# The rotation of the queries moved from two engines to GpSimd, in a decoder layer with a new order of work

## The edit

GpSimd now does the whole rotation of the queries from qb: cosine product, two sine products, sum. ScalarE's copy into qb frees the queries' bank. VectorE's two fused operations and its addition are gone, and so are the tables cosq (ScalarE) and bqw (VectorE) and their semaphores. The times of all steps are new, so every engine's order of work changes, and with it the banks that items take. TIMES, BEGIN and PACE are cut here to a few entries of each side.

```diff
-        w:wq A46.561 V66.138  w:wo A31.013 V58.895  w:fb V68.303  w:bias P33.829 V68.922  w:bs A27.275
+        w:wq A56.92  V69.671  w:wo A39.25  V52.253  w:fb V33.947  w:bias P31.025 V42.071
-        x1T P61.154 A63.367 V64.124 | xb G94.638 | q P65.455 A68.29 | rotq G75.078 V69.043 | qa V70.519
-        qp A73.128 V73.693 | qput S49.801 | qget S58.963""",
+        x1T P61.425 A62.902 V63.944 | xb G93.971 | q P65.305 A67.401 | rotq G79.494 | qp A73.113 V74.651
+        qput S47.766 | qget S49.369""",
...
-           "down": ("DVE", "down"), ..., "q": ("DVE", "rotq"),
+           "down": ("DVE", "down"), ..., "q": ("ACT", "q"),
...
             def rotq(g):                                    # GpSimd
-                pool.wait_ge(*qb_s.at(g))
-                if g >= 1:
-                    pool.wait_ge(*qr_s.at(g - 1))
+                pool.wait_ge(*ringA.emptied(g, "q"))
+                if g == 0:
+                    pool.wait_ge(turn_s, 1)
                 else:
-                    pool.wait_ge(turn_s, 1)
+                    pool.wait_ge(*qparts.at(g - 1))
+                    pool.wait_ge(*qh_s.at(g - 1))
+                pool.tensor_tensor(qt1[:, :, :], qb[:, :, :], cosT, ALU.mult)
                 for e in range(2):
                     ins = pool.tensor_tensor(qt2[:, e, :], qb[:, 1 - e, :], sinT[:, e, :], ALU.mult)
-                ins.then_inc(qs_s.sem, 1)
+                own.settle(ins)
+                pool.tensor_tensor(qt1[:, :, :], qt1[:, :, :], qt2[:, :, :], ALU.add).then_inc(qr_s.sem, 1)
...
-            def query_cosines(g):                           # ScalarE
-                act.wait_ge(turn_s, 1)
-                act.activation(flat(cosq), flat(turn[:, 0]), ACT.Copy, scale=2.0 ** -8).then_inc(cosq_s, 1)
...
             def queries(g):                                 # ScalarE
...
-                ins.then_inc(qb_s.sem, 1)
+                ins.then_inc(ringA.free_sem(g, "q"), 1)
...
             def query_biases(g):                            # VectorE
                 dve.wait_ge(bcol_s, 1)
                 dve.wait_ge(wsc_s, 2)
-                dve.tensor_scalar(bqw[:, :], bcol[:, 2:4], wsc[:, 0, 1:2], None, ALU.mult)
                 dve.tensor_scalar(bqs, bcol[:, 2:4], pre[:, 1:2], None, ALU.mult).then_inc(bs_s, 1)
...
-            def rotq(g):                                    # VectorE
-                dve.wait_ge(*qb_s.at(g))
-                if g == 0:
-                    dve.wait_ge(cosq_s, 1)
-                else:
-                    dve.wait_ge(*qh_s.at(g - 1))
-                for e in range(2):
-                    ins = dve.scalar_tensor_tensor(qt1[:, e, :], bankA[ringA.slot(g, "q")][:, e * T:(e + 1) * T],
-                                                   bqw[:, e:e + 1], cosq[:, e, :], ALU.add, ALU.mult)
-                ins.then_inc(ringA.free_sem(g, "q"), 1)
-
-            def rotated(g):
-                dve.wait_ge(*ringA.emptied(g, "q"))
-                dve.wait_ge(*qs_s.at(g))
-                dve.tensor_tensor(qt1[:, :, :], qt1[:, :, :], qt2[:, :, :], ALU.add).then_inc(qr_s.sem, 1)
```

More of the change, by code:

```diff
@@ L69 @@
     "weights": """
[L70 to L80, removed]
@@ L81 @@
-        w:bs A27.275 | w:tab V42.848 | w:wk A36.828 V43.641 | w:wq A46.561 V66.138
-        w:wv A38.424 V37.349 | w:wo A31.013 V58.895""",
-    "recurrent": """
[L84 to L90, removed]
+        w:s V-290.436 P6.498 | w:m V-285.257 A-110.604 P11.696 | w:a V-158.68 | w:iv V2.182
@@ new lines @@
+        w:g1 A-96.547 P15.09 | w:g2 V-2.008 A13.595 P15.27 | w:gate V20.773 | w:down G23.193
+        w:bv P30.206 A29.921 | w:bias P31.025 V42.071 | w:h0 P82.497 | w:h1 P59.352 | w:h2 P35.082
+        w:h3 P37.224 | w:h4 P29.057 | w:h5 P65.61 | w:h6 P81.149 | w:h7 P44.416 | w:h8 P44.829
+        w:h9 P55.537 | w:h10 P92.253 | w:h11 P37.641 | w:h12 P40.752 | w:h13 P38.479 | w:h14 P31.138
+        w:h15 P109.005 | w:h16 P40.519 | w:h17 P49.353 | w:h18 P49.768 | w:h19 P78.305 | w:h20 P75.003
+        w:h21 P65.112 | w:h22 P39.323 | w:h23 P45.636 | w:h24 P35.276 | w:h25 P77.218 | w:h26 P50.637
@@ new lines @@
+        w:h27 P68.176 | w:h28 P51.358 | w:h29 P41.783 | w:h30 P44.715 | w:h31 P36.1
+        w:mask V34.054 S32.694 P38.426 | w:sgn V3.353 | w:k0 V43.749 | w:k2 V21.939 | w:k1.0 A33.845
+        w:k1.1 A64.808 | w:k1.2 A83.001 | w:k1.3 A94.655 | w:rope G12.827 P26.746 A25.851
+        w:bqk P28.349 A25.981 | w:sq A16.762 P21.065 V29.395 G30.697 | w:fl V30.555 | w:fb V33.947
+        w:tab V39.88 | w:wk A33.916 V41.643 | w:wq A56.92 V69.671 | w:wv A44.655 V49.351
+        w:wo A39.25 V52.253""",
@@ new lines @@
+    "recurrent": """
+        loadx S37.944 | scale A5.888 G0.491 V-2.84 | stat1 G17.256 | round V12.063 | xqT P13.823 A15.402
+        iv0 P17.855 A20.512 V21.554 | iv1 P23.357 A25.8 V26.28 | a P16.785 A18.978 | aT P22.612 A25.673
+        sq A26.151 | ivT P26.096 V29.749 | cum V30.428 | recur V31.172 | rec P34.757 A33.938 V37.676
+        max2 V37.692 | stat2 G39.004 | round2 V38.731 | rqT P39.62 A42.31 | gate0 P41.87 A43.327 V45.638
+        gate1 P43.023 A44.899 V46.394 | stat3 G59.464 | round3 V47.556 | sqT P50.616 A52.534
+        down P54.83 V54.93 | bn V56.719 G69.427 | x1 V61.185""",
@@ L91 @@
     "keys": """
-        loadc S8.333 | kT P40.097 A43.281 | v P51.546 A52.956 | rotk G50.234 | kp A49.973 G59.859
-        kput S25.139 | kget S49.148""",
+        loadc S13.503 | kT P40.185 A41.515 | v P50.836 A52.612 | rotk G51.985 | kp A50.135 G61.096
+        kput S36.017 | kget S37.888""",
     "context": """
-        cn A17.026 P20.556 V22.485 G29.98 | cs A26.695 V28.36 | cg G41.162""",
+        cn A18.424 P19.76 V20.399 G32.661 | cs A25.268 V30.3 | cg G38.699""",
     "queries": """
-        x1T P61.154 A63.367 V64.124 | xb G94.638 | q P65.455 A68.29 | rotq G75.078 V69.043 | qa V70.519
@@ L98 @@
-        qp A73.128 V73.693 | qput S49.801 | qget S58.963""",
+        x1T P61.425 A62.902 V63.944 | xb G93.971 | q P65.305 A67.401 | rotq G79.494 | qp A73.113 V74.651
+        qput S47.766 | qget S49.369""",
     "scores": """
-        score0 P88.994 V92.486 | score1 P90.08 V93.793 | score2 P92.136 V95.096 | score3 P93.693 V97.221
-        score4 P100.1 V102.012 | score5 P100.41 V103.437 | score6 P104.903 V107.14
-        score7 P105.453 V109.778 | max P111.415 A111.993 V113.455 | maxrow S94.62""",
+        score0 P90.212 V92.544 | score1 P90.969 V94.404 | score2 P92.297 V95.825
@@ L103 @@
+        score3 P93.487 V97.015 | score4 P98.111 V100.476 | score5 P99.629 V102.314
+        score6 P103.61 V105.791 | score7 P103.89 V108.628 | max P110.334 A112.177 V112.916
+        maxrow S92.021""",
     "values": """
-        exp0.0 P114.314 A119.228 | exp0.1 P114.359 A121.896 | pv0 P120.813 | exp1.0 P120.788 A122.915
-        exp1.1 P121.013 A125.062 | pv1 P123.27 A128.527 | exp2.0 P121.059 A125.192
-        exp2.1 P123.351 A127.002 | pv2 P125.256 | exp3.0 P124.295 A127.635 | exp3.1 P125.222 A128.409
@@ L107 @@
-        pv3 P129.378 A135.691 | oTok P132.294 V136.42 | oT P137.549 A138.411 V139.216
-        wo P139.405 V142.533 | bn2 V142.639 G147.525 | x2 V145.022""",
-    "network": """
[L110 to L117, removed]
+        exp0.0 P115.838 A118.354 | exp0.1 P117.396 A119.426 | pv0 P121.642 | exp1.0 P120.794 A119.706
@@ new lines @@
+        exp1.1 P121.745 A120.987 | pv1 P125.314 A127.124 | exp2.0 P121.901 A121.687
+        exp2.1 P125.194 A123.64 | pv2 P126.517 | exp3.0 P125.907 A126.289 | exp3.1 P126.078 A126.613
+        pv3 P129.235 A131.888 | oTok P132.543 V135.888 | oT P136.504 A140.356 V138.307
+        wo P138.615 V139.925 | bn2 V140.856 G149.455 | x2 V144.337""",
+    "network": """
+        x2T P144.857 A146.282 V146.891 | l0_0 P148.76 A150.161 V151.399
+        l0_1 P150.714 A151.849 V153.138 | l0_2 P153.593 A155.419 V155.915
+        l0_3 P153.699 A155.851 V156.054 | l1_0.0 P156.497 | l1_0.1 P156.74 | l1_0.2 P160.58
+        l1_0.3 P161.564 A164.596 V166.011 | l1_1.0 P161.784 | l1_1.1 P165.715 | l1_1.2 P165.899
+        l1_1.3 P166.301 A167.697 V171.179 | l1_2.0 P166.866 | l1_2.1 P170.342 | l1_2.2 P172.085
+        l1_2.3 P174.882 A176.598 V179.736 | l1_3.0 P178.397 | l1_3.1 P180.751 | l1_3.2 P184.006
+        l1_3.3 P184.801 A188.027 V186.817 | l2.0 P190.213 | l2.1 P191.357 | l2.2 P191.847
+        l2.3 P193.971 V196.539 | bn3 V204.432 G219.686 | out A222.438 | store S218.037""",
@@ L121 @@
     "weights": [0],
[L122 to L133, removed]
@@ L134 @@
-    "network": [5.157, 51.796, 100.391, 148.374, 195.302, 243.617, 291.703, 338.823,
-                386.354, 433.629, 482.065, 530.579, 577.752, 626.5, 674.731, 721.1],
+    "recurrent": [3.63, 53.785, 96.065, 143.004, 189.913, 237.627, 284.98, 332.814,
+                  379.782, 427.476, 474.647, 521.098, 568.821, 616.366, 663.341, 711.526],
+    "keys": [-1.976, 24.426, 99.566, 147.888, 196.443, 243.507, 290.669, 338.586,
+             385.795, 434.239, 478.98, 526.788, 574.791, 621.344, 669.464, 717.106],
@@ new lines @@
```

(35 more changed lines are left out.)

## The program it belongs to

```
x = layernorm(x + recurrent(x))

Q = query @ Wq.T + bq              # query is x, 16 heads of 16 channels
K = key   @ Wk.T + bk              # key and value are the context
V = value @ Wv.T + bv
def apply_rope(x, cos, sin):
    x2 = stack([-x[..., 1::2], x[..., 0::2]])   # neighbours exchanged
    return x * cos + x2 * sin
Q, K = apply_rope(Q, cos, sin), apply_rope(K, cos, sin)
attn = softmax(where(mask == 0, lowest, Q @ K.T / sqrt(16)))
x = layernorm(x + (attn @ V) @ Wo.T + bo)
x = layernorm(x + network(x))
```

## Where the time went without the edit

| | |
|---|---|
| median of 3 runs | 838.7 us (838.39 to 839.18) |
| profiled execution | 837.73 us, its span 835.9 us |
| TensorE matmuls busy | 760.5 us, 91% |
| VectorE busy | 648.2 us, 78%, 1286 instructions |
| ScalarE busy | 593.8 us, 71%, 988 instructions |
| GpSimd busy | 320.9 us, 38%, 579 instructions |
| mean granted clock of TensorE | 0.981 |
| sine products of the queries (L749, GpSimd) | 32 of 725 ns |
| copy of the queries (L940, ScalarE) | 32 of 466 ns |
| low part of the queries (L1686, VectorE) | 16 of 692 ns |

### One profiled run, no edit

How to read it: one execution, slowest core, us unless ns; L and a number is a source line. 1 busy time by engine, 2 the same in 40 slices (tenths; PEclk the granted TensorE clock), 3 DMA queues, 4 the chain that set the end, 5 groups by cost and what they waited for, 6 DMA issues and landing times.

```text
span 835.9 us, 18770 instructions
## 1 busy us (share of the span) xinstructions
PE 760.5 (91%) x7149; PEld 549.7 (66%) x7182; DVE 648.2 (78%) x1286; ACT 593.8 (71%) x988; POOL 320.9 (38%) x579
## 2 busy tenths in 40 slices
PE   1598666999999999999999999999999999999996
PEld 0444234768686768676777768686868677776675
DVE  5776869787878889796979797887889697957242
ACT  7756475968778695969597877868695959663622
POOL 7675315244343534452515444342444252320001
PEclk9889789999999999999999999999999999999998
DMA  9001210211202020202011120202120102020000
GB/s 300 17 26 51 58 42 18 58 34 41 65 27 77 27 78 27 77 24 69 25 53 42 44 62 27 77 28 77 27 74 27 56 18 56 20 60 19 12 4 26
DMA packets 53032, 40.73 MB, mean 49 GB/s; under 512 B 7344, under 2 KB 52432, under 8 KB 52944
## 3 DMA queue, kind: packets, MB, share of 16 engines
q1 hardware_dynamic: 52944, 39.53, 16.1%
HBM read 26.66 MB, written 12.59 MB: 47 GB/s over the span
## 4 chain that ended last, share of the span: by engine, by line
PE 52%; ACT 17%; DVE 15%; issue 6%; POOL 1%; ACTq 0%; DVEq 0%; POOLq 0%
PE bankC L1339 15%; ACT pr L986 8%; PE bankC L1355 6%; PE bankC L1323 6%; DVE nmax L1692 4%; PE bankA L1130 4%; PE bankA L1205 4%; PE bankA L1111 3%; PE bankA L1284 3%; PE slotB L1253 3%; PE bankA L1198 3%; PE slotB L1271 2%; ACT L986 2%; PE bankA L1121 1%; ACT h1h L1015 1%
## 5 line engine op out<-in xcount | busy, mean ns | idle before, releaser
L1339 PE MATMUL bankC<-h0h,w 128*128 128x256 f16 x1024 | 232.2, 273 | 0.5 <-DVE h0l L1736 0.5
L1339 PE MATMUL bankC<-h0l,w 128*128 128x256 f16 x1024 | 231.5, 273 | 0.0
L1692 DVE TENSOR_REDUCE nmax<-slotB 128x4 f32<-128x1024 f32 x128 | 152.4, 1211 | 3.6 <-PE slotB L1253 3.1
L986 ACT ACTIVATE pr<-slotB,cscale 128x1024 f32<-128x1024 f32 x128 | 135.4, 1115 | 3.4 <-PE slotB L1271 2.7
L1339 PEld LDWEIGHTS bankC<-h0h,w 128*128 128x128 f16 x1024 | 100.1, 98 | 28.4 <-issue 15.6
L1339 PEld LDWEIGHTS bankC<-h0l,w 128*128 128x128 f16 x1024 | 100.2, 98 | 12.3
L1284 PE MATMUL bankA<-pr,v_aug 128*32 128x256 f32 x1024 | 70.0, 389 | 0.2 <-ACT pr L986 0.2
L1736 DVE SCALAR_TENSOR_TENSOR h1l<-bankC,h1h 128x512 f16<-128x512 f32 x64 | 43.5, 680 | 27.4 <-ACT h1h L1015 27.3
L1323 PE MATMUL bankC<-xh,w 128*128 128x256 f16 x256 | 58.7, 273 | 2.0 <-DVE h0l L1736 1.2
L1015 ACT ACTIVATE h1h<-bankC 128x512 f16<-128x512 f32 x64 | 37.9, 592 | 30.0 <-PE bankC L1339 29.7
L1355 PE MATMUL bankC<-w,h1h 128*128 128x256 f16 x256 | 58.4, 273 | 0.7 <-DVE h1l L1736 0.6
(11 more groups left out here) (266 smaller groups left out, 1796.4 us busy)
## 6 DMA issues: line engine op xcount, KB each, us to landing
x<-in_x SPq DMA_DIRECT2D x16, 256.0 KB, 2.8
cT<-in_ctxT SPq DMA_DIRECT2D x16, 256.0 KB, 3.1
scr<-kpart SPq DMA_DIRECT2D x16, 256.0 KB, 2.3
scr<-qpart SPq DMA_DIRECT2D x16, 256.0 KB, 2.3
k_st<-scr SPq DMA_DIRECT2D x32, 128.0 KB
q_st<-scr SPq DMA_DIRECT2D x32, 128.0 KB, 2.8
out<-x SPq DMA_DIRECT2D x16, 256.0 KB, 2.1
k_st<-scr SPq DMA_DIRECT2D x32, 64.0 KB
```

The costliest lines, as they stand in the source:

```text
L986: act.activation(pr[i % 2][:, c, :, :].rearrange("p h s -> p (h s)"), slotB[ringB.slot(g, name)][:, :], ACT.Exp, scale=cscale[:, g:g + 1])\
L1339: ins = pe.matmul(bankC[ringC.slot(g, name)][:, e * T:(e + 1) * T], w_1[:, i // 2, (2 * m + e) * P:(2 * m + e + 1) * P], (h0h, h0l)[i % 2] ...
L1692: dve.tensor_reduce(nmax[:, 0:H * NT].rearrange("p (a q b n) -> p q n a b", a=2, q=NHG, b=2)[:, hg, n], slotB[ringB.slot(g, name)][:, :].r ...
```

## On the chip

About level: a run takes 0.16% less time than it did.

The changed kernel takes 837.89 us (median of 20 runs, 835.82 to 838.55) against 838.64 us (median of 20 runs, 837.24 to 841.51): ratio 0.9984, 95% interval 0.9977 to 0.9992. By the medians it is faster by 0.75 us, 0.09%; the ratio goes by all runs and not by the two medians, and makes it 0.16%, or 1.3 us.

The account below looks back on a forecast made before the run. TensorE was taken to bound the kernel once groups run interleaved. Gains of 2 us (queries' bank), 0.5 (biases) and 1.6 (VectorE's ramp work) sum to 4.1 us, of which 3 were kept: 835.8 us, range 830.5 to 841.5.

Parts of the forecast that it names:

- the new order as nothing on average: All engines' order of work: the new order, with TensorE's work unchanged, was taken to change nothing on average.
- Queries' bank freed by ScalarE's copy: TensorE's second input projection: most of its 2.4 us of waits for VectorE's reading of the bank comes back, 2 us.
- the gain mainly in the ramp: First 200 us, where groups 0 and 1 form chains with VectorE: most gain lies there; at most 2% in the steady part.
- VectorE's relief: Ramp chains: about one group's 1.65 us of removed VectorE work comes off before TensorE fills, counted as 1.6 us.
- The biases moved away: Ramp: bias and output-bias operations no longer precede VectorE's low part of x1s, for which TensorE waited 2.7 us; about 0.5 us.
- the later rotated queries: Queries ready about 4.0 instead of 2.3 us after the copy; no cost, scores start later and group 0 has other chains.
- The way to the slower side: GpSimd's rotation delays its small factors: 2.5 us in the ramp plus 15 x 0.2 us lost, 842 us; slower given 0.25.

## Review

### Why the prediction was near, and which steps of it failed

The prediction was faster by 2.9 us (835.8 us, range 830.5 to 841.5); measured is faster by 0.75 us by the medians, 1.3 us by the ratio of all runs (0.9984, 0.9977 to 0.9992). Direction and range held; the size was two to four times too large. That the sum came near is in part luck: it looked for the gain in the ramp, and there the changed kernel lost.

The main cause of the outcome is that a gain in the steady part was given back at both ends. Between 160 and 700 us TensorE was busy for 533.83 instead of 529.15 us, 4.7 us more. At 160 us it had 657.30 instead of 653.06 us of work still before it, 4.2 us more, and in the last group about 1 us was lost. Neither the move nor the order makes that gain alone:

| kernel | ratio to before | TensorE busy, 160 to 700 us | its waits there for exponentials / for the queries' bank | its work left at 160 us |
|---|---|---|---|---|
| before | 1 | 529.15 us | 3.4 / 1.9 us | 653.06 us |
| rotation moved, old order | 1.0033 | 530.85 us | 5.1 / none | 654.97 us |
| new order, old rotation | 1.0071 | 527.45 us | 0.2 / 5.9 us | 658.43 us |
| both, the changed kernel | 0.9984 | 533.83 us | 0.5 / none | 657.30 us |

(The last three columns are from one traced execution each; "none" is none of 0.2 us or more.)

- The prediction took the new order as nothing on average. That step failed, and it is the largest. With the rotation of before, the new order took TensorE's waits for ScalarE's exponentials away and made those for the queries' bank three times as long, and the kernel took 845.67 us, 0.71% slower. With the moved rotation the bank's waits are gone too. So the move is worth 0.9% in the new order (0.9984 against 1.0071), and in the old order it costs 0.33% (842.0 us). The places of VectorE's two steps in the new order with the old rotation were one choice, and the order was not made for them, so part of the 0.71% may be theirs.
- Queries' bank freed by ScalarE's copy instead of VectorE's reading, 2 us expected. This step was right: the 2.4 us of waits for VectorE's reading, 1.9 of them between 160 and 700 us, vanished in both kernels with the moved rotation, and in the old order TensorE gained 1.7 us of work in that stretch.
- The prediction looked for the gain mainly in the ramp of the first 200 us. That failed: the gain is in the steady part, and the ramp lost 4.2 us. About 1.6 us off the ramp's chains by VectorE's relief was not seen. The biases moved away from ahead of VectorE's low part of x1s, for 0.5 us, did shorten the wait meant: at 70 us TensorE waited 0.20 instead of 2.47 us for it. That did not last: the transpose of group 0's score maxima starts at 109.17 us, where it was 108.83 us before.
- Of the ramp's loss a large part is TensorE's clock, which the prediction did not look at. The mean granted clock was 0.61 instead of 0.80 from 80 to 120 us. The new table spreads the idle products, whose results nobody reads, otherwise: seven blocks of four stood between 81 and 107 us before, and two stand there after. Nine more blocks in the same kernel raised the clock to 0.86, cut the work left at 160 us to 654.79 us, 2.5 of the 4.2 us, and took the time from 837.89 us to 835.92 us, by the ratios 2.2 us.
- The prediction said that the later rotated queries (about 4.0 instead of 2.3 us after the copy) cost nothing, as scores start long after and TensorE has other chains in group 0. This failed, as it is ScalarE and not TensorE that waits. In the old order it waited 1.72 us for GpSimd's sum of group 1, with group 0's exponentials queued behind. Leaving groups 0 and 1 with the old rotation took the move in that order from 1.0033 to 0.9992 of the time before, 3.4 us; that shows the place, while the part of ScalarE's wait in it is read from the trace. In the changed kernel group 1's queries are copied earlier (at 109.47 instead of 114.52 us) and ScalarE does not wait there. In the last group it does, for 4.15 instead of 2.38 us, and the last group's score maxima start 0.9 us later than before, though those of the group ahead start at the same time. No run took that wait away.
- The new order is not the only way to that time. With the rotation moved from group 2 on and the order of before the kernel took 837.93 us, ratio 0.9992 (0.9978 to 1.0005), which can't be told from the changed kernel's.
- The old order in the ramp joined to the new one behind it took 840.92 us, 0.26% slower than before. That does not show that the old ramp is worse: joined so, TensorE had 658.59 us of work left at 160 us, 3.6 us more than with the old order throughout.
- The way to the slower side that was named, GpSimd's small factors held up by the rotation, did not come. Between 160 and 700 us TensorE waited 0.3 us in all for the normalized x of the changed kernel.

The Trainium skill, page "TensorE: Matmul & The Clock Gate", section "What's actually happening", says that the array's clock has two levels and that recent activity of TensorE holds the higher one. The trace and the run with more idle products agree: in the changed kernel a wait of 3.45 us for VectorE's scan stands at 77.5 us, the granted clock from 80 to 85 us is 0.70 and from 85 to 95 us 0.50, the level of 1.2 GHz; with products put into that wait it stays 1.00 up to 100 us.

Not settled: the 1.7 us of the ramp's 4.2 us that the idle products did not give back. One candidate is VectorE's order around group 0's attention output. A swap of one reduction there shortened TensorE's wait from 2.95 to 1.82 us and gave 837.11 us, a ratio of 0.9980 (0.9969 to 0.9990), within the noise of the changed kernel's. Nor do the traces hold all of the difference between the move in the old order and the changed kernel: 4.1 us by the medians, 1.5 us by the spans of the two traced executions (837.9 and 836.4 us).

### What to carry to other kernels

When work moves to a slower engine, look for who waits for its result in program order, and what stands behind that waiter in its queue: here it was an engine that the change hardly touched. Look for it at both ends of the kernel, where no other group's work fills the wait. Judge a change and its schedule together and apart (two by two), as here both halves alone are slower than nothing. And in a ramp with many waits, ask what the new order does to the idle products that hold TensorE's clock, before the chains are counted.

### What the runs showed of the hardware

- Two VectorE roundings of 512 elements (scalar operands, in and out of SBUF) that take 0.88 us in the kernel before took 1.89 us where GpSimd's 512 wide product ran at the same time, which itself took 1.49 instead of 1.27 us. The kernel with one swap in VectorE's order shows the same pair, 1.89 and 1.49 us. In the changed kernel the roundings' longest single one is 1490 ns, with a median of 486 ns; before, the longest was 489 ns. The Trainium skill, page "GPSIMD Engine Reference", section "Key points", says that GpSimd shares its SBUF interfaces with VectorE and contends with instructions in a two port mode or with two SBUF inputs. The overlap in these traces agrees as far as both slow down together; no run here took it away, and no row shows the mode in which the roundings ran. In sum it is small: VectorE's busy time fell by 25.3 us where 26.4 us of operations were removed (32 of 480 and 16 of 693 ns).
- The clock can be bought in time: 36 idle products more made the kernel 2.2 us faster, though each block of four takes 0.9 us of TensorE at full clock. Within one kernel the time went with the clock as well: of the twelve runs with the rotation moved from group 2 on, the shortest took 835.66 us at a mean granted clock of 0.982, the longest 841.74 us at 0.972.
